# The copy of the values moved from VectorE to ScalarE, and the value weights packed to 54 columns

### Which function is being tuned?

```python
qkv = layer_norm(x) @ qkv_w + qkv_b                 # per window, N = 49 tokens
attn = softmax(q * scale @ k.T + bias + mask)       # per head
out = (attn @ v) @ proj_w + proj_b
x = x + out
x = x + gelu(layer_norm(x) @ fc1_w + fc1_b) @ fc2_w + fc2_b
```

### What does the change do?

ScalarE makes the copy of the values, first of all in its iteration, instead of VectorE. In V3 the two images' value columns (24 channels and 3 columns of ones each) stand side by side in 27 + 27 = 54 columns, where they had two slots of 32 columns. The product at L970 uses these 54 columns as its stationary matrix and writes 54 PSUM partitions for each half. The constants, the parameters' places and the matrix that spreads the sums follow the new layout.

```diff
+VB = HC + HP
+VW = 2 * VB
...
-        V3 = sb("V3", [M2, 4, 2 * P, HP, HI])
+        V3 = sb("V3", [M2, 4, 2 * P, HP, VW])
...
+            def evac_v(j):
+                act.wait_ge(v_mm, gv(j, 1, 1))
+                if j.before(1):
+                    act.wait_ge(lined, 1)
+                for i in range(2):
+                    r, o = HI * i, VB * i
+                    src = strided(pA[r:r + N, 0, 0:1], [[HC, 2 * P], [D, HP], [1, D]])
+                    dst = strided(V3[r:r + N, j.mod(4), 0, 0, o:o + 1], [[HP * VW, 2 * P], [VW + D, HP], [1, D]])
+                    last = act.activation(dst, src, ACT.Copy)
+                last.then_inc(v_done, 1)
...
             def iteration(a, b, c, d, e, f):
+                if b:
+                    evac_v(b)
                 if e:
                     square(e, ctr2_mm, pB, sq2, sq2_done)
...
-            chain(dve.memset(pA[:, 0, :], 0.0))
+            chain(dve.memset(pA[:, :, :], 0.0))
...
-            def evac_v(j):
-                dve.wait_ge(v_mm, gv(j, 1, 1))
-                for i in range(2):
-                    r = HI * i
-                    src = strided(pA[r:r + N, 0, 0:1], [[HC, 2 * P], [D, HP], [1, D]])
-                    dst = strided(V3[r:r + N, j.mod(4), 0, 0, 32 * i:32 * i + 1], [[HP * HI, 2 * P], [HI + D, HP], [1, D]])
-                    last = dve.tensor_copy(dst, src)
-                last.then_inc(v_done, 1)
...
                 if b:
-                    evac_v(b)
                     maxima(b, 0, c)
...
-                                last = mm(pA[HI * hh:HI * hh + HI, wh, N * k:N * (k + 1)],
+                                last = mm(pA[HI * hh:HI * hh + VW, wh, N * k:N * (k + 1)],
                                           V3[:, j.mod(4), 2 * (J * wh + k) + hh, h, :],
                                           E[:, j.mod(2), k, 2 * wh + hh, h, :], start=(h == 0), stop=(h == HP - 1))
```

More of the change, by code:

```diff
@@ L198, in build @@
         zeroed = sem("zeroed")
+        lined = sem("lined")
         const_in = sem("const_in")
@@ L239, in headcol @@
         def headcol(t, j, v, o=0):
-            heads = [q // 2 if j == BV else q % 2 for q in range(4)]
-            return [(cols[32 * q:32 * q + HC, t, j:j + 1],
-                     v[o + HC * hh:o + HC * hh + HC].rearrange("(c a) -> c a", a=1)) for q, hh in enumerate(heads)]
+            rows = [(HI * hh + VB * i if j == BV else HI * i + 32 * hh, hh) for i in range(2) for hh in range(2)]
+            return [(cols[r:r + HC, t, j:j + 1], v[o + HC * hh:o + HC * hh + HC].rearrange("(c a) -> c a", a=1))
+                    for r, hh in rows]
         par = []
@@ L251, in build @@
                         par.append((tile[r:r + C, t, 32 * hh:32 * hh + HC], wqkv[:, o:o + HC]))
-                    at, o = HI * hh + r // 2, 2 * C + HC * hh
+                    at, o = HI * hh + (VB if r else 0), 2 * C + HC * hh
                     par.append((wvh[0:C, t, at:at + HC], wqkv[:, o:o + HC]))
@@ L680, in _ @@
                 for i in range(2):
-                    r, o = HI * i, 32 * i + HC + h
-                    last = dve.memset(strided(V3[r:r + N, 0, 0, h, o:o + 1], [[HP * HI, 4 * 2 * P]]), 1.0)
-            chain(last)
+                    r, o = HI * i, VB * i + HC + h
+                    last = dve.memset(strided(V3[r:r + N, 0, 0, h, o:o + 1], [[HP * VW, 4 * 2 * P]]), 1.0)
+            last.then_inc(lined, 1)
             def maxima(j, k, c):
@@ L1189, in constants @@
     for q in range(4):
-        spread[32 * q + HC, 32 * q + HC + HP:32 * q + 32] = 1.0
+        rv = HI * (q // 2) + VB * (q % 2)
+        spread[HI * (q // 2) + HC, HI * (q // 2) + VW:HI * (q // 2) + HI] = 0.5
         for h in range(HP):
@@ L1194, in constants @@
             headmask[32 * q + HC + h, h] = 1.0
-            spread[32 * q + HC + h, 32 * q + D * h:32 * q + D * (h + 1)] = 1.0
-            spread[32 * q + HC + h, 32 * q + HC + h] = 1.0
+            spread[rv + HC + h, rv + D * h:rv + D * (h + 1)] = 1.0
+            spread[rv + HC + h, rv + HC + h] = 1.0
     for r, m in ((0, 0), (HI, N)):
```

### What did one profiled run look like?

The page is one execution under the profiler, slowest core; times in us unless marked ns, Lnnn a source line. Parts: engine busy times, 40 slices in busy tenths (PEclk is TensorE's granted clock), DMA queues, the critical chain, the costliest instruction groups (busy, mean ns, idle before and its releaser), DMA issues.

```text
span 7557.8 us, 329797 instructions
## 1 busy us (share of the span) xinstructions
PE 7211.2 (95%) x144058; PEld 5157.4 (68%) x144058; DVE 3710.5 (49%) x7474; ACT 4087.5 (54%) x6145; POOL 2232.9 (30%) x2070
## 2 busy tenths in 40 slices
PE   6879999999999999999999999999999999999997
PEld 4866666666666666666666666676666666666664
DVE  5145555555555554444444444445555555455544
ACT  0025555655565656555655565565656565555550
POOL 4013333333333333333333333333333333333320
PEclk9999999999999999999999999999999999999995
DMA  7000000000000000000000000000000000000007
GB/s 240 1 15 22 24 22 24 22 23 22 24 22 23 22 23 22 23 23 22 22 23 23 23 22 23 23 22 23 22 23 22 24 22 23 22 23 22 23 17 224
DMA packets 287571, 243.57 MB, mean 32 GB/s; under 512 B 42174, under 2 KB 281760, under 8 KB 285856
## 3 DMA queue, kind: packets, MB, share of 16 engines
q1 hardware_dynamic: 241506, 179.61, 8.8%
q10 hardware_dynamic: 36414, 19.95, 0.9%
q0 software_dynamic: 8192, 22.49, 0.9%
HBM read 112.73 MB, written 109.18 MB: 29 GB/s over the span
## 4 chain that ended last, share of the span: by engine, by line
PE 84%; DVE 9%; issue 3%; DMA 3%; ACT 0%; POOL 0%; SPq 0%; POOLq 0%; DVEq 0%; ACTq 0%
PE pA L970 15%; PE pS L928 10%; PE pA L891 7%; PE pS L941 7%; DVE V L717 5%; PE pB L1027 5%; PE pA L1019 4%; PE pB L1010 4%; PE pB L1048 4%; PE pB L1067 4%; PE pS L950 4%; PE pA L897 3%; DVE x L759 3%; PE pA L987 3%; PE pB L979 3%
## 5 line engine op out<-in xcount | busy, mean ns | idle before, releaser
L439 POOL TENSOR_TENSOR Kbd<-KT,headmask 128x588 f32<-128x588 f32 x768 | 895.6, 1166 | 3621.3 <-DVE KT L703 3621.3
L692 DVE TENSOR_REDUCE mx<-pS 113x12 f32<-113x588 f32 x1536 | 1180.9, 769 | 1087.8 <-PE pS L950 1071.6
L499 ACT ACTIVATE E<-pS 113x588 f32<-113x588 f32 x1536 | 1008.3, 656 | 634.7 <-DVE mx L692 604.5
L928 PE MATMUL pS<-bias,stackr 128*128 128x296 f32 x6096 | 1333.7, 341 | 3.5 <-ACT E L499 3.3
L483 ACT ACTIVATE sq<-pB 112x392 f32<-112x392 f32 x768 | 379.7, 494 | 1674.3 <-PE pB L979 1674.2
L439 POOL TENSOR_TENSOR Qbd<-Qt,headmask 128x588 f32<-128x588 f32 x768 | 896.0, 1167 | 1208.2 <-DVE Qt L697 1208.2
L970 PEld LDWEIGHTS pA<-E,V 113*64 113x64 f32 x36864 | 1110.4, 138 | 110.7 <-issue 110.6
L970 PE MATMUL pA<-E,V 113*64 113x49 f32 x36864 | 1158.8, 223 | 0.8 <-ACT va L488 0.8
L928 PEld LDWEIGHTS pS<-bias,stackr 128*128 128x128 f32 x6096 | 931.9, 189 | 327.2 <-issue 160.7
L941 PE MATMUL pS<-Kbd,Qt 24*49 24x147 f32 x24576 | 765.2, 304 | 0.0
L950 PE MATMUL pS<-Qbd,KT 27*49 27x147 f32 x24576 | 707.1, 285 | 0.0
(11 more groups left out here) (126 smaller groups left out, 9758.8 us busy)
## 6 DMA issues: line engine op xcount, KB each, us to landing
xin<-xT SPq DMA_DIRECT2D x384, 98.0 KB, 2.0
xT<-xout SPq DMA_DIRECT2D x384, 98.0 KB, 1.9
xin<-xT SPq DMA_DIRECT2D x384, 73.5 KB, 1.9
xT<-xout SPq DMA_DIRECT2D x384, 73.5 KB, 1.8
xT<-cm POOLq DMA_DIRECT2D x128, 171.5 KB, 3.8
cm<-xT SPq DMA_DIRECT2D x128, 171.5 KB, 3.4
tm<-in_x SPq DMA_DIRECT2D x128, 147.0 KB
out<-tm ACTq DMA_DIRECT2D x128, 147.0 KB
```

Of the source, the lines that this page charges most:

```text
L439: return pool.tensor_tensor(y, x, m, ALU.mult)
L499: act.activation(e, s, ACT.Exp).then_inc(exp_done, 1)
L692: dve.tensor_reduce(m, s, AX.X, ALU.max).then_inc(mx_done, 1)
L928: mm(pS[:, q, S1:S1 + 2 * SW], stackr[:, :], rows, start=True, stop=False)
```

### How fast was the old version?

| | |
|---|---|
| median of three runs | 7548.97 us (7547.27 to 7554.15) |
| time of the profiled execution | 7559.47 us |
| its span in the trace | 7557.8 us |
| mean granted clock of TensorE | 0.985 of full speed |
| TensorE matmul busy | 7211.2 us (95%) |
| TensorE weight load busy | 5157.4 us (68%) |
| ScalarE busy | 4087.5 us (54%) |
| VectorE busy | 3710.5 us (49%) |
| GpSimd busy | 2232.9 us (30%) |
| TensorE share of the chain that ended last | 84% |
| VectorE share of that chain | 9%, of it 5% the copy L717 |

### What was expected?

TensorE was taken to bound the main loop, busy 95% of the span. 7549 - 115 (wait) - 150 (product with the values) = 7284 us; predicted 7285 us, range 7240 to 7435 us.

### Did it help?

Change in run time: -4.0%.

The kernel after takes 7257.58 us (median of four runs, 7252.61 to 7258.72), the kernel before 7551.56 us in the same comparison. The ratio is 0.9602, with a 95% interval of 0.959 to 0.9614: 4% faster, 294 us. In the profiled executions the span fell from 7557.8 to 7254.8 us.

What follows compares the result with a forecast made beforehand.

Steps and rivals of the forecast that it cites:

- That only TensorE's stream counts: Main loop: TensorE is busy 95% of the span, so the time falls only by what its stream loses.
- The wait, forecast at 115 us: TensorE's wait before L891 for VectorE's copy of the values, 117.7 us in all; 0.3 us a step goes, 115 us.
- The hold by the square: Square ends at 3009.47, so the next L979, at 3009.76, can't start before about 3009.6; part of the gain held back.
- The time of ScalarE's copy: Both copies on the idle ScalarE take 1.0 to 1.1 us, done near 3007.3, long before 3009.14.
- The product, forecast at 150 us: L970, bound by loading stationary columns, goes from 29.4 to 25.3 ns a record with 54 columns; 0.39 us a step.
- The way to a slower kernel: Copy needs its own activation table; two 1.3 us loads a step delay square and L979: about 7706 us; slower 0.02.

### Why was the prediction right?

The measured 7257.6 us lies inside 7240 to 7435 us, 27 us under the 7285 us that were forecast. The main cause is twofold, and both parts were named: TensorE bounds the kernel, and its stream lost a wait (the copy on ScalarE alone: 7556.2 to 7427.5 us) and the time of ten stationary columns for each product with the values (the 54 columns alone: 7556.2 to 7400.4 us). One step of the forecast, how much of the wait the square would hold back, came out through a gain that it doesn't name.

**That only TensorE's stream counts** held. ScalarE got 0.38 ms more work and VectorE 0.39 ms less. That VectorE's smaller load isn't what counted was tried: with the 54 columns and the copy left on VectorE, behind the residual, the kernel took 7400.4 us, and with the copy only moved ahead of the residual 7297.2 us, near the 7257.6 us of the full change.

**The wait, forecast at 115 us**, measured 129 us (medians) to 143 us (spans). This term was undersized. TensorE had to wait for VectorE's copy of the values before the maxima product, which writes the same PSUM tile. The term was taken from the idle time there, 117.7 us or 0.31 us a step on average. But the end of a matmul in the trace is modelled, and in an undisturbed stream the next group starts before it: in the kernel after, the first centering product runs from 3008.20 to 3008.76, and the maxima product starts at 3008.69. A stall is longer than the idle time shown by that overlap, 0.07 us, which over 384 steps is 27 us. It is read better from start to start: in the stream the first centering product is followed by the maxima product, the second centering product and the variance product. From the first of these starts to the last (3008.20 to 3009.92) the kernel after needs 1.72 us. Before it was 2.03 us (3008.34 to 3010.37) in the unshifted block, and 2.16 us in the two blocks with the shifted image, whose residual has a third instruction:

```profile
1515.46 0.56 PE L979 MATMUL pB<-x,center 48*64 48x196 f32 x8
...
1516.39 0.68 PE L891 MATMUL pA<-select,mx 113*128 113x98 f32 x4 [0.36 <-DVE V L717]
...
1517.00 0.56 PE L979 MATMUL pB<-xin,center 48*64 48x196 f32 x8
...
1517.62 0.56 PE L987 MATMUL pA<-sq,ones 48*64 48x196 f32 x8
```

That makes 0.31 and 0.44 us, and over 128 unshifted and 256 shifted steps about 152 us as an estimate, a little above what the spans show.

**The hold by the square** was forecast, and it came: ScalarE squares what the first centering product wrote to pB, and the second centering product, which writes there too, couldn't start before the square had ended. It starts at 3009.47, 0.14 us after the square's end. But the forecast didn't carry this through. By its own numbers the second centering product could move only from 3009.76 to 3009.6, about 0.16 us, and yet it counted 0.3 us a step, with the remark that the other steps shift along. The trace has what it foresaw: from the first to the second centering product the time fell only from 1.42 to 1.27 us. The rest came from a wait that the forecast doesn't name. The variance product had been standing behind VectorE's addition of the maxima, which itself came late because of the copy; from the second centering product to the variance product the time fell from 0.61 to 0.45 us. The two effects of 0.16 us cancel. That the 0.3 us a step held in spite of the square was in this part luck.

**The time of ScalarE's copy**, two instructions, was forecast at 1.0 to 1.1 us, ending near 3007.3. It took 1.04 us and ended at 3007.22.

**The product, forecast at 150 us**, measured 156 us. It was a reading of two lines: the product with the values, with 64 stationary columns at 29.4 ns from the start of one of its 96 records a step to the next, and the product that makes the values, with 49 columns at 23.2 ns, their moving tiles nearly alike. The line between them gave 25.3 ns for 54. The trace after gives (2.60 - 0.214)/95 = 25.1 ns. The forecast took the length of the last record from the other product; with the 0.209 us of its own the second point is (0.94 - 0.209)/31 = 23.6 ns, and the straight line would have given some 25.5 ns and about 140 us. The reading that the stationary columns set the spacing holds from 64 down to 54: 0.42 ns a column. It doesn't hold all the way: in a kernel that leaves out 14 of the 54 columns the spacing is 22.1 ns, not the 19.1 of the straight line. That it is the loading of the columns, and not the multiplying with them or the writing of their results, is argued: no run here changes one without the others. One load record lasted 138 ns with 64 columns, 130 ns with 54 and 116 ns with 40. The Trainium skill ("TensorE: Matmul & The Clock Gate", section "LDWEIGHTS (loading the stationary operand)") says that a load takes about the number of columns divided by 1.2, in ns, whatever the number of rows. As an estimate from it, on the assumption that the loads of two products, whose results go to PSUM partitions from 0 and from 64, run side by side, which no run here tests, a record needs half of that: 26.7 ns for 64 columns and 22.5 for 54. The traces have 29.3 and 25.1, so they agree with the estimate in the difference, 4.2 ns, with some 2.6 ns on top of each; for 40 columns the same sum, with the 2.6 ns, gives 19.3 ns, and there the measured 22.1 disagrees.

**The way to a slower kernel**, a table load for Copy, didn't come about: the page shows the same 384 + 384 table loads as before. This agrees with the Trainium skill ("ScalarE: Activation LUTs", section "Table sets: the hidden batching unit"), by which the cheap functions, copy among them, are in every set.

### What carries over to other kernels?

When one engine bounds the kernel, look for what its stream waits for and ask what stands ahead of the awaited instruction in the other engine's order: moving a 1.1 us copy ahead of a residual of 0.75 to 0.87 us brought 103 us of 7400 us without moving any work to another engine, and an engine that was idle just then brought the last 40 us. When a wait goes, follow the stream to the next two or three waits behind it: here one grew and one shrank, by 0.16 us each. For small matmuls compare the spacing from start to start of two groups that differ in stationary columns only: where it follows the columns, padding of the stationary operand costs time on every product, even though the weight loads seem to overlap with the products. Size a stall from start to start and not from the idle column, and in each stage that has another shape.

### What did the runs show of the hardware?

ScalarE's copy took 486 ns into the layout with 64 columns and 515 ns into that with 54, the same 49x384 elements from the same PSUM tile. VectorE's copy, at the same place behind the residual, was 555 ns into the first and 556 ns into the second (medians), so it didn't change. What makes ScalarE 6% slower on the denser rows stays open; it was off the critical path.

The same float32 product with 49 moving columns whose results go in turn to PSUM partitions from 0 and from 64, runs at 29.3, 25.1 and 22.1 ns a record with 64, 54 and 40 stationary columns: 4.2 ns less for the first ten columns and only 3.0 ns for the next fourteen. The granted clock was 0.985 to 0.987 of full speed in the profiled executions of all these kernels.
